# All items on all engines in another order, and VectorE's waits on its own instructions

## The edit

Every item keeps its code, but for the waits; the list stands in another order from its first line to its last, and so do the items within each engine. The helper wait_apart is gone: its five users (stats_hidden, mean_hidden, mean_x, add_bias, mean_out) wait in the ordinary way, and the semaphore that it counted is removed. The heads of both lists and a piece of the attention stage of both:

```diff
@@ -56,72 +56,71 @@
...
-    line_net:0 sums_net:0 fill:0 small_constants:0 mean_net:0 centre_net:0 moments_by_part:0 moments_net:0 warm_up:0 stats_x:0
-    line_net:1 split_net:0 warm_up:1 line_net:2 guard_net:0 rest_net:0 line_net:3 stats_x:1 root_net:0 mean_x:0 stats_x:2
-    turn_roots:0 stats_x:3 mean_x:1 mean_x:2 mean_x:3 scale_net:0 root_x:0 null_key:0 hi_hidden:0 scale_net:1 hi_w1:0
-    root_null_key:0 scale_null_key:0 scale_net:2 silu_net:0 hidden_product:0 lo_w1:0@gpsimd hi_hidden:1 lo_hidden:0 hi_hidden:2
-    silu_net:1 shift_x:0 silu_net:2 lo_hidden:1 hi_w1:1 lo_hidden:2 normalise_x:0 hidden_product:1 lo_w1:1@vector normalise_x:1
-    null_key_weights:0 normalise_x:2 scale_net:3 hidden_low:0 hidden_low:1 normalise_x:3 hidden_low:2 turn_x:0 hi_x:0 turn_x:1
-    turn_x:2 null_key_weights:1 null_weights:0 hidden_product:2 hi_hidden:3 hi_x:1 lo_x:0 silu_net:3 lo_x:1 hidden_low:3 hi_wq:0
-    hidden_low:4 hidden_low:5 hidden_low:6 turn_x:3 lo_hidden:3 hi_wq:1 hidden_low:7 lo_wq:0@vector hidden_product:3 hi_x:2
...
-    drain_q:4 invert:0 lo_q:6@vector exponent:8 add_bias:10 scores:11 scores:12 add_bias:11 exponent:9 scores:13 turn:2 add_bias:12
-    null_distance:2 exponent:10 spread:0 turn:3 drain:2@scalar add_bias:13 turn_q:5 denominator:1 square_q:7 scores:14 invert:1
-    scores:15 drain:3@vector turn:4 spread:1 exponent:11 pv:0 add_bias:14 exponent:12 add_bias:15 exponent:13 pv:1 scores:16 sum_q:7
-    null_distance:3 denominator:2 null_exponent:2 hi_wo:2 scores:17 drain:4@vector scores:18 turn:5 exponent:14 add_bias:16 turn:6
...
+    warm_up:0 warm_up:1 small_constants:0 line_net:0 fill:0 sums_net:0 mean_net:0 centre_net:0 moments_by_part:0 moments_net:0
+    split_net:0 line_net:1 line_net:2 guard_net:0 rest_net:0 line_net:3 stats_x:0 root_net:0 stats_x:1 stats_x:2 turn_roots:0
+    mean_x:0 scale_net:0 scale_net:1 hi_hidden:0 mean_x:1 stats_x:3 silu_net:0 mean_x:2 hi_hidden:1 mean_x:3 scale_net:2 root_x:0
+    hi_w1:0 lo_hidden:0 scale_net:3 hi_hidden:2 hidden_product:0 lo_w1:0@gpsimd silu_net:1 shift_x:0 silu_net:2 lo_hidden:1
+    hi_hidden:3 hi_w1:1 null_key:0 silu_net:3 hidden_product:1 lo_hidden:2 root_null_key:0 normalise_x:0 lo_hidden:3 normalise_x:1
+    lo_w1:1@vector null_key_weights:0 hidden_low:0 hi_wq:0 hidden_low:1 hidden_low:2 scale_null_key:0 turn_x:0 normalise_x:2
+    lo_wq:0@vector normalise_x:3 hi_x:0 turn_x:1 turn_x:2 hidden_product:2 hi_x:1 lo_x:0 hi_x:2 null_key_weights:1 null_weights:0
+    hi_wq:1 hidden_low:3 hidden_low:4 lo_x:1 turn_x:3 hidden_low:5 hi_x:3 hidden_low:6 lo_wq:1@vector hidden_low:7 hidden_product:3
...
+    denominator:1 drain:0@vector exponent:8 invert:0 invert:1 lo_q:6@vector exponent:9 scores:11 scores:12 add_bias:11 drain_q:4
+    scores:13 add_bias:12 null_distance:2 turn:2 scores:14 add_bias:13 scores:15 drain:2@scalar turn:3 add_bias:14 exponent:10
+    add_bias:15 square_q:7 scores:16 drain:3@vector null_distance:3 turn:4 spread:0 exponent:11 pv:0 sum_q:7 exponent:12 spread:1
+    exponent:13 add_bias:16 denominator:2 scores:17 exponent:14 scores:18 add_bias:17 scores:19 null_exponent:2 turn:5 hi_wo:2
...
@@ -348,7 +347,6 @@
         h_mm = sem("h_mm")
         tab_ps = sem("tab_ps")
         rows_out = sem("rows_out")
-        passed = sem("passed")
 
         x_in = [sem(f"x_in{t}") for t in range(T)]
         stats = sem("stats")
@@ -1210,11 +1208,6 @@
 
         @block.vector
         def _(dve):
-            def wait_apart(sem, value):
-
-                dve.wait_ge(sem, value)
-                dve.sem_inc(passed, 1)
-
             def null_key():
 
                 dve.wait_ge(cols_in, 16 * 4)
@@ -1310,12 +1303,12 @@
 
             def stats_hidden(m):
 
-                wait_apart(z_sum, m + 1)
+                dve.wait_ge(z_sum, m + 1)
                 dve.bn_stats(zbn6[:, m, :], z[:, m, :]).then_inc(z_stats, 1)
 
             def mean_hidden(m):
 
-                wait_apart(z_stats, m + 1)
+                dve.wait_ge(z_stats, m + 1)
                 dve.bn_aggr(zmv[:, m, :], zbn6[:, m, :]).then_inc(z_mv, 1)
 
             def centre_hidden(m):
@@ -1336,7 +1329,7 @@
 
             def mean_x(t):
 
-                wait_apart(stats, t + 1)
+                dve.wait_ge(stats, t + 1)
                 dve.bn_aggr(mv[:, t, :], bn6[:, t, :]).then_inc(mv_ready, 1)
 
             def shift_x():
@@ -1440,7 +1433,7 @@
                     dve.wait_ge(nsn_ready, T * (2 * p // HC + 1))
                     wait(dve, pt_ps, TURNS * (p - 2) + GROUPS if p >= 2 else 0)
                     wait(dve, dn_ready, 2 * p - 2)
-                wait_apart(qk_ps, 2 * T * p + i + 1)
+                dve.wait_ge(qk_ps, 2 * T * p + i + 1)
                 dve.tensor_tensor_reduce(pr[:, s, S_AT[t]:S_AT[t] + S_N[t]], ps_s[i % SBANKS][:, 0:S_N[t]],
                                          tb[p % 2][:, h, 0:S_N[t]], 1.0, nsn[:, t, 2 * p + h:2 * p + h + 1],
                                          ALU.add, ALU.min, mn[:, s, t:t + 1]).then_inc(biased, 1)
@@ -1478,7 +1471,7 @@
 
             def mean_out(t):
 
-                wait_apart(cstats, t + 1)
+                dve.wait_ge(cstats, t + 1)
                 dve.bn_aggr(cmv[:, t, :], cbn6[:, t, :]).then_inc(cmv_ready, 1)
 
             def centre_out(t):
```

More of the change, by code:

```diff
@@ L67 @@
[L67 to L82, removed]
@@ L87 @@
[L87 to L102, removed]
@@ L103 @@
[L103 to L110, removed]
@@ L111 @@
-    denominator:12 pv:16 add_bias:54 scores:55 null_exponent:12 turn:34 drain:34@scalar add_bias:55 turn:35 lo_out:4@vector
-    null_distance:13 scores:56 drain:35 scores:57 add_bias:56 scores:58 exponent:52 turn:36 turn:37 invert:12 add_bias:57
-    exponent:53 pv:17 exponent:54 drain:36@vector out:4 drain:37@scalar add_bias:58 scores:59 exponent:55 scores:60 add_bias:59
-    null_exponent:13 scores:61 exponent:56 scale_out:5 turn:38 null_distance:14 denominator:13 out:12 spread:12 exponent:57
@@ L115 @@
-    drain:38@vector exponent:58 turn:39 add_bias:60 turn:40 exponent:59 null_exponent:14 scores:62 denominator:14 invert:13
-    drain:39@scalar add_bias:61 scores:63 pv:18 spread:13 hi_out:5 add_bias:62 exponent:60 pv:19 turn:41 add_bias:63 drain:40@vector
-    null_distance:15 out:16 exponent:61 lo_out:5@gpsimd lo_nvw:0 exponent:62 out:17 exponent:63 turn:42 drain:41 pv:20
-    drain:42@vector null_exponent:15 denominator:15 drain:43@scalar out:5 spread:14 drain:44@vector turn:43 turn:44 out:18
@@ L119 @@
-    drain:45@scalar out:19 invert:14 scale_out:6 turn:45 invert:15 spread:15 pv:21 hi_out:6 pv:22 turn:46 drain:47 turn:47 out:13
-    drain:46@vector lo_out:6@vector turn_null:0 pv:23 scale_out:7 lo_out:7@gpsimd out:24 out:6 hi_out:7 out:20 hi_null:0 out:21
-    lo_null:0 out:14 out:7 out_null:0 out:22 stats_out:0 out:23 mean_out:0 centre_out:0 root_out:0 out:15 out_null:1 out_null:2
-    stats_out:1 out:25 stats_out:2 out:26 add_residual:0 out:27 mean_out:1 out:28 mean_out:2 root_out:1 centre_out:1 out:29
@@ L123 @@
-    centre_out:2 root_out:2 out:30 add_residual:1 out:31 add_residual:2 out_null:3 stats_out:3 mean_out:3 centre_out:3 root_out:3
-    add_residual:3
+    warm_up:0 warm_up:1 small_constants:0 line_net:0 fill:0 sums_net:0 mean_net:0 centre_net:0 moments_by_part:0 moments_net:0
+    split_net:0 line_net:1 line_net:2 guard_net:0 rest_net:0 line_net:3 stats_x:0 root_net:0 stats_x:1 stats_x:2 turn_roots:0
+    mean_x:0 scale_net:0 scale_net:1 hi_hidden:0 mean_x:1 stats_x:3 silu_net:0 mean_x:2 hi_hidden:1 mean_x:3 scale_net:2 root_x:0
@@ new lines @@
+    hi_wq:1 hidden_low:3 hidden_low:4 lo_x:1 turn_x:3 hidden_low:5 hi_x:3 hidden_low:6 lo_wq:1@vector hidden_low:7 hidden_product:3
+    hi_wq:2 lo_x:2 hi_wq:3 lo_wq:2@gpsimd lo_x:3 hidden_low:8 hidden_low:9 hidden_low:10 hidden_low:11 null_weights:1 hidden_low:12
+    hidden_low:13 hidden_low:14 hidden_low:15 lo_wq:3@gpsimd project_q:0 sum:0 sum:1 sum:2 stats:0 null_key_weights:2 stats:1
+    project_q:1 square_q:0 stats:2 mean:0 sum:3 null_key_weights:3 sum_q:0 mean:1 stats:3 project_q:2 square_q:1 null_weights:2
@@ new lines @@
+    root_q:0 null_weights:3 centre:0 hi_wkv:0 project_q:3 root_hidden:0 centre:1 hi_wo:0 root_hidden:1 mean:2 lo_wkv:0 silu:0
+    root_hidden:2 scale_q:0 silu:1 turn_hidden:0 mean:3 sum_q:1 root_hidden:3 square_q:2 turn_hidden:1 keys_values:0 square_q:3
+    centre:2 root_q:1 hi_q:0 centre:3 silu:2 sum_q:2 silu:3 scale_q:1 root_q:2 turn_hidden:2 drain_hidden:0 turn_hidden:3 sum_q:3
+    drain_hidden:1 keys_values:1 hi_q:1 lo_q:0@vector root_q:3 drain_hidden:2 lo_q:1@vector drain_hidden:3 scale_q:2 square_k:0
@@ new lines @@
+    hi_wo:1 lo_wo:0@gpsimd turn_q:0 scale_q:3 table_product:0 square_k:1 project_q:4 hi_q:2 take_kv:0 square_q:4 root_k:0
+    place_mask:0 finish_table:0 null_scores:0 scale_k:0 null_scores:1 turn_q:1 null_value_columns:0 null_scores:2 project_q:5 hi_q:3
+    lo_q:2@gpsimd sum_q:4 copy_k:0 drain_q:0 root_q:4 lo_q:3@vector lo_k:0 drain_q:1 turn_q:2 scale_q:4 turn_k:0 lo_wo:1@gpsimd
```

(47 more changed lines are left out.)

## What the kernel has to compute

```python
xn = ln(x, g_norm)                                  # x: 512 x 512
q = l2norm(heads(xn @ Wq)) * q_scale                # 16 heads x 64
k, v = split(xn @ Wkv); k, v = [null_k; k], [null_v; v]
k = l2norm(k) * k_scale
h = silu(ln(pos @ w0 + b0, g0)); h = silu(ln(h @ w1 + b1, g1))
bias = (h @ w2 + b2)[i - j]                         # 16 x 512 x 512
sim = q @ k.T * 8 + [null_attn_bias, bias]          # causal and masked
out = x + ln(heads_joined(softmax(sim) @ v) @ Wout, g_out)
```

## Where the time went without the edit

| | before |
|---|---|
| median of 3 runs | 177.46 us (176.73 to 177.52) |
| profiled execution, its own time | 175.08 us |
| its span, slowest core (core 4) | 173.4 us |
| spans of the 8 cores | 169.9 to 173.4 us |
| TensorE matmul busy | 148.0 us, 85% |
| VectorE busy | 122.8 us, 71% |
| ScalarE busy | 106.3 us, 61% |
| GpSimd busy | 84.8 us, 49% |
| add_bias on VectorE: 64 instructions | 33.1 us busy, 13.3 us idle before them |
| chain that ended last, by engine | PE 58%, ACT 9%, POOL 9%, DMA 7%, DVE 6%, issue 4% |

### Its profile

One profiled execution on the slowest core, in us unless ns is written; L12 is line 12 of the kernel. 1 busy time (PEld: TensorE's weight loads), 2 busy tenths in 40 slices (PEclk: granted clock), 3 DMA queues, 4 the chain that ended last, 5 costly groups with the idle time before them and its releaser, 6 DMA issues.

```text
span 173.4 us, 3092 instructions; the slowest of 8 cores (169.9 to 173.4 us)
## 1 busy us (share of the span) xinstructions
PE 148.0 (85%) x924; PEld 106.0 (61%) x924; DVE 122.8 (71%) x318; ACT 106.3 (61%) x252; POOL 84.8 (49%) x149
## 2 busy tenths in 40 slices
PE   0564266898999999979997999999999999999970
PEld 0563053786888977627755565756665776767850
DVE  0283499899898768489779875785867685332883
ACT  3414155992267658699899996695988796222000
POOL 8422395039989985973317981251423133202131
PEclk9999999999999999999999999999999999999999
DMA  1884972034000006703739008952336000000041
GB/s 1 201 286 117 322 248 72 0 80 166 0 0 0 4 11 106 166 4 46 228 38 221 17 21 144 265 122 34 117 38 117 0 2 4 0 0 4 4 180 62
DMA packets 11459, 14.95 MB, mean 86 GB/s; under 512 B 4273, under 2 KB 5106, under 8 KB 11442
## 3 DMA queue, kind: packets, MB, share of 16 engines
q1 hardware_dynamic: 11442, 14.74, 34.2%
HBM read 12.73 MB, written 1.09 MB: 80 GB/s over the span
## 4 chain that ended last, share of the span: by engine, by line
PE 58%; ACT 9%; POOL 9%; DMA 7%; DVE 6%; issue 4%; SPq 4%; POOLq 0%; DVEq 0%; ACTq 0%
PE ps_o L755 11%; PE ps_pt L730 9%; PE ps_g L674 7%; PE ps_g L770 7%; PE ps_s L770 7%; DMA ks_row<-L_cond_k_scale 7%; PE ps_s L720 4%; PE ps_s L721 4%; POOL wq_lo L454 3%; ACT pr L976 3%; POOL rq L1104 2%; PE ps_pt L740 2%; ACT wq_hi L890 2%; PE ps_s L644 2%; POOL pr L1132 1%
## 5 line engine op out<-in xcount | busy, mean ns | idle before, releaser
L1444 DVE CUSTOM_DVE_ANT_0 pr<-ps_s,tb,nsn 128x512 f32<-128x512 f32 (+1 forms) x64 | 33.1, 545 | 13.3 <-PE ps_s L721 12.9
L976 ACT ACTIVATE pr<-pr,mn 128x512 f32<-128x512 f32 (+1 forms) x64 | 35.1, 552 | 2.4 <-DVE mn L1444 2.1
L730 PE MATMUL ps_pt<-ident,pr 128*128 128x128 f32 x160 | 22.3, 274 | 0.9 <-DVE pts L1459 0.9
L1459 DVE COPY pts<-ps_pt 128x512 f32<-128x512 f32 x23 | 15.5, 687 | 9.7 <-PE ps_pt L730 9.0
L755 PE MATMUL ps_o<-pts,v 128*64 128x512 f32 (+3 forms) x128 | 20.8, 445 | 0.0
L730 PEld LDWEIGHTS ps_pt<-ident,pr 128*128 128x128 f32 x160 | 18.3, 141 | 3.6 <-issue 1.9
L720 PE MATMUL ps_s<-ka,qa 128*128 128x512 f16 (+1 forms) x64 | 18.6, 302 | 1.2 <-DVE mn L1444 1.2
L721 PE MATMUL ps_s<-kb,qb 65*128 65x512 f16 (+1 forms) x64 | 18.4, 300 | 0.0
L1104 POOL TENSOR_TENSOR rq<-qssg,half 128x8 f32<-128x8 f32 x8 | 15.0, 1882 | 3.6 <-DVE qssg L1378 3.5
L1156 POOL TENSOR_TENSOR dn<-nsn,mn 128x4 f32<-128x4 f32 x16 | 3.9, 246 | 25.7 <-DVE mn L1444 25.7
L989 ACT ACTIVATE pts<-ps_pt 128x512 f32<-128x512 f32 x17 | 10.0, 594 | 9.4 <-PE ps_pt L730 8.8
(11 more groups left out here) (261 smaller groups left out, 389.4 us busy)
## 6 DMA issues: line engine op xcount, KB each, us to landing
tb<-bias_rows SPq DMA_DIRECT2D x8, 512.0 KB, 6.0
xs<-x SPq DMA_DIRECT2D x8, 256.0 KB, 6.0
qa<-L_cond_Wq SPq DMA_DIRECT2D x4, 512.0 KB, 13.0
xs<-L_cond_Wout SPq DMA_DIRECT2D x4, 512.0 KB, 6.5
pr<-L_cond_w SPq DMA_DIRECT2D x2, 512.0 KB, 8.0
qb<-qa SPq DMA_DIRECT2D x7, 128.0 KB, 2.3
out<-xs SPq DMA_DIRECT2D x3, 256.0 KB, 2.1
tb<-L_cond_b SPq DMA_DIRECT2D x1, 256.0 KB, 8.3
```

Source lines behind the costliest of these rows:

```text
L730: mm = pe.transpose(ps_pt[n % 2][:, col + (t - b) * P:col + (t - b + 1) * P], pr[:, slot(p, h), S_AT[t] + (t - b) * P:S_AT[t] + (t - b + 1 ...
L976: act.activation(e, e, ACT.Exp, bias=mn[:, s, t:t + 1], scale=-1.0, accum_out=rs[:, s, t:t + 1]).then_inc(exp_done, 1)
L1444: dve.tensor_tensor_reduce(pr[:, s, S_AT[t]:S_AT[t] + S_N[t]], ps_s[i % SBANKS][:, 0:S_N[t]], tb[p % 2][:, h, 0:S_N[t]], 1.0, nsn[:, t, 2 ...
L1459: dve.tensor_copy(pts[:, n % PSLOTS, :], ps_pt[m % 2][:]).then_inc(pt_drained[m % 2], 1)
```

## A guess before measuring

The prediction took TensorE to bound the kernel from about 60 us on, but not the head, where it waits for the low part of w1. Sum: 177.46 - 3.5 = about 174.0 us, range 171.0 to 177.3 us.

## Timing with the edit

Change in run time: -4.4%.

The kernel takes 169.2 us after the change against 177.09 us before (medians of 4 runs each); the ratio is 0.9561, with an interval from 0.9486 to 0.9636. It is faster by 7.9 us by the medians, more than twice what was forecast (3.5 us), and outside the range. One of the four executions after took 186.94 us, disturbed: the four cores of one die showed a granted clock near 0.8, and the ratio leaves it out.

A forecast was written before the change was run, and what follows sets the result against it.

The forecast's parts named there:

- the one that the prediction named: Head: GpSimd's low part of w1 comes only at 20.60 us, behind VectorE's null key, idle 4.77 us for the key scales.
- the carried waits: VectorE: one short semaphore instruction fewer in 64 score steps and 16 others, worth below 0.5 us.
- The step that failed: Head: the low part of w1 can start 4.3 us earlier, near 16.3 us; 3.5 us of it reach the end.
- VectorE's 14.43 busy us of 15: Head, 20 to 35 us: VectorE taken as full with 14.43 us, while TensorE works 9.89 of 15 us.
- The attention order: Attention stage: the new order counted as neutral, as TensorE idles there only some 1 us in 30.
- The rival of a wait per pair of heads: Attention: TensorE waits for VectorE or ScalarE once per pair, 8 times 0.6 us, ending at 178.8 us; chance of slower 0.11.
- the earlier warm-up: Head: TensorE's warm-up products run earlier, which looks worth nothing either way.
- The cost that was feared: GpSimd: the null key's weights start later, perhaps 3 us, but GpSimd had room.

## Review

### Why the prediction was wrong in its size

**What made the kernel faster.** The main cause is the one that the prediction named: in the kernel before, GpSimd's low part of w1, and behind it nearly all of the head, stood in the lists behind three tiny steps of the null key, and these behind the load of the key scales. On every core of the profiled execution VectorE waited for that load, and the span was the start of its first use (15.9 to 19.4 us) plus 154 us. With only these three steps put back in the changed kernel it took 174.91 us instead of 169.2, so they carry 5.7 of the 7.9 us. The remaining 2 us come from the rest of the change; the carried waits put alone into the old order measured 0.3 us in the traces and nothing that can be told apart in time (ratio 0.9965, 0.9918 to 1.0013).

**The step that failed.** The prediction said that the low part of w1 would start 4.3 us earlier and took 3.5 us of it as reaching the end, so a share of that start was all the gain it had. The start moved by 4.9 us in the median core (19.85 to 14.95). The end moved by more than the start, 8.45 us in the median core's span, and no share of the start can give that. What was missed stands behind it: the first q projection moved by 8.25 us (39.45 to 31.2), 4.9 us by the earlier start and 3.35 because the stretch from the low part of w1 to the first q projection got shorter. With the null key alone moved in the old order that stretch took 17.2 us on five cores, against 19.6 before on seven of the eight cores, so 2.4 us of the shortening come with the null key itself.

**Why that stretch shrank.** The prediction read VectorE's 14.43 busy us of 15 as work. Part of it was standing still inside instructions. The timeline of core 4 of the kernel before:

```profile
20.60 2.34 POOL L450 TENSOR_TENSOR wo_lo<-pr,wo_hi 128x1024 fp32r<-128x1024 f32 x1
...
20.67 2.36 DVE L1229 SCALAR_TENSOR_TENSOR nk_row<-nk_row,nk_ss,s_row 128x64 f32<-128x64 f32 x1
...
23.11 2.38 POOL L1132 TENSOR_TENSOR of<-qa,nk_row 128x1024 f32<-128x1024 f32 x1 [0.16 <-DVE nk_row L1229]
23.55 2.48 DVE L1302 TENSOR_TENSOR ot_lo<-pts,ot_hi 128x512 fp32r<-128x512 f32 x1
...
25.44 2.85 POOL L1132 TENSOR_TENSOR rb<-qa,nk_row 128x1024 f32<-128x1024 f32 x1
...
25.95 2.35 DVE L1346 SCALAR_TENSOR_TENSOR shift<-mv,rstd 128x4 f32<-128x4 f32 x1
```

Here the scaling of the null key (128x64) took 2.36 us, the first low part of the hidden layer 2.48 us and shift_x, with four elements a partition, 2.35 us, each while GpSimd ran a product or difference of 2.34 to 2.85 us. In the same trace the last low part of the hidden layer, of the same size as the first, took 0.69 us. With the null key moved alone, or in the changed kernel, the same null-key step takes 0.28 us; shift_x took 0.15 us with the null key moved alone, and 1.78 in the changed kernel, where it again meets GpSimd but ahead of the load. A row of a tiny instruction with a duration of over 2 us stood among those that the prediction quoted (shift_x, 2.35) and wasn't read as a wait.

**The null key was the cause, but not enough by itself.** Moving only the null key in the old order gave 177.24 us over eleven executions, against 177.15 for the kernel before in the same round: no gain in the timed median, though its three quickest give a ratio of 0.9797 (0.9738 to 0.9855). Five cores spanned 164.9 to 167.0 us, but on three VectorE still waited for the key scales (0.90 to 2.03 us), its two low parts of Wq then met GpSimd's and took 4.54 us instead of 2.35, TensorE waited 4.6 to 5.0 us, and the slowest core is what is timed. In each of the eleven executions two to four cores spanned over 170 us; in three of the four executions of the changed kernel (168.25 to 169.99 us) none spanned over 168.3. The changed kernel does VectorE's first low part of Wq 5.5 to 6.2 us ahead of the second, and GpSimd starts 0.96 us or more behind the start of the second on all eight cores. On none of them does the first q projection wait as it did. With the head of the new order alone three executions took 170.18, 170.92 and 175.09 us, the last with one slow core of 173.6 us, so the new head isn't shown to be free of such a meeting. The prediction didn't ask what the earlier work would run into; a forecast of that single move would have been as wrong on the other side.

**What held, and what came out by luck.** The carried waits were put below 0.5 us: 0.3 measured in the old order. The attention order was counted as neutral: 0.45 us in the median core. The rival of a wait per pair of heads didn't come: TensorE is busy 30.00 of the 30 us from 120 to 150 us as before. The move of the first stats_x, for whose rows of x VectorE idled 1.8 us on the slowest core ahead of the network's moments, was left out of the sum, and with the null key moved too it added nothing. That is luck in part: VectorE then waited up to 2.23 us for TensorE's 16 warm-up products instead. The prediction took the earlier warm-up as worth nothing. In the changed kernel, where both stand elsewhere, the last step of the moments on VectorE starts at 8.2 to 8.8 us instead of 10.9 to 12.0; no run moved the warm-up alone, so its share of the remaining 2 us isn't known. The cost that was feared, null-key weights some 3 us later on GpSimd, didn't come: they start at 21.5 us in the median core, against 22.4 before.

**What stays open.** Between the first and the last scores the changed kernel needs 67.65 us, with the separate waits kept 68.75 (medians of the cores, one execution each). In the old order the carried waits gave only 0.3 us, and the times of the two kernels, 169.2 and 170.08 us, have overlapping intervals. Core by core, from the first scores to the end, the changed kernel takes 99.0 to 99.6 us and the one with separate waits 99.7 to 101.2. Carried waits may so be worth about 1 us in the new order, above the 0.5 us of the forecast, but that wasn't settled. Nor is it shown what else in the new order makes up the rest of the remaining 2 us.

### What to carry to other kernels

When one list orders all engines, look for a small item that waits for a late load and stands ahead of large work on another engine: compare, core by core, the landing of that load with the span, and where the difference is constant the load sets the time. Take the durations of tiny instructions seriously: a row of four elements a partition that took 2.35 us here was a wait, and its engine wasn't full. Compare it with the same instruction elsewhere in the trace. And judge a move by the slowest core: work moved earlier can meet another engine's work on some of the cores, and leave the median of the slowest core where it was.

### What the runs showed of the hardware

A VectorE instruction with two inputs in SBUF, the memory on the chip, and a GpSimd instruction that reads SBUF waited for each other as a whole. With the null key moved and the first low part of Wq made earlier, VectorE's second low part of Wq (128x1024, two SBUF inputs) took 1.22 us on a core where it started 0.22 us ahead of GpSimd's, and 3.42 us on one where it started 0.18 us behind it. That is its own 1.2 us plus the rest of GpSimd's 2.38 (28.99 + 2.38 - 29.17 = 2.20). It holds the other way too: in the changed kernel GpSimd's product took 3.42 instead of about 2.4 us behind a VectorE instruction of 1.23 us that had begun 0.05 us earlier. The Trainium skill, "SBUF — State Buffer", section "Who interferes with whom", says that a VectorE instruction with two SBUF inputs contends with a GpSimd instruction that reads SBUF, and that whichever issues first holds the shared ports for its whole length while the other fully blocks. The trace agrees, in both directions.

Not every VectorE instruction was held up. In the changed kernel (core 1) a reduction with one SBUF input took 1.22 us at 26.98, as elsewhere, though GpSimd's product of 2.41 us had begun at 26.91. But one input alone didn't make an instruction safe: a tensor_scalar of 128x8 took 1.93 us at 38.18, until GpSimd's product that had begun at 37.70 ended at 40.09, and 0.17 us where it met none.

Where VectorE's second low part of Wq came behind GpSimd's, TensorE sat idle for lack of the last low part of x, and behind that hole it was slower as well. Core 0, then core 5 of the kernel with only the null key moved, busy time by stretch:

```profile
25.00:35.00 10.00, 6.13 (x29) 4.65 (x27) 9.56 (x9) 5.36 (x7) 8.23 (x3) 0.94 0.59 147
35.00:40.00 5.00, 4.28 (x10) 3.44 (x11) 4.78 (x10) 1.06 (x1) 4.92 (x5) 0.50 0.41 160
```

```profile
25.00:35.00 10.00, 8.64 (x40) 6.73 (x39) 9.34 (x13) 5.50 (x8) 7.20 (x4) 1.00 0.67 169
35.00:40.00 5.00, 5.00 (x23) 3.99 (x23) 4.73 (x10) 2.15 (x3) 4.92 (x5) 1.00 0.09 35
```

After the 4.6 us of waiting, core 0 has a granted clock of 0.50 from 35 to 40 us, which is the level of 1.2 GHz, and does 10 matmuls in 4.28 busy us; core 5, which hardly waited, has 1.00, 2.4 GHz, and does 23 in 5.00. From the first q projection to the first scores core 0 takes 34.8 us and core 5 32.6: with the 3.1 us by which the projection starts later, that makes up the 5.2 us between their spans, within 0.1. The other two cores with the hole had 0.50 and 0.58 in these 5 us. Not every hole was followed by the low clock: with the null key's three steps put back in the changed kernel, TensorE of core 3 waited 7.4 us for the low part of w1, worked only 0.10 us from 20 to 25 us, and had 1.00 from 25 to 35.
